# Dense table lookup in chunks of 8 by 16 keys: two selection passes per chunk in place of four

## The chip, the cores and the metric

One core of one Trainium2 chip runs the whole program in one launch. The metric is the device time in microseconds; the time before is the median of three runs.

## The reference, cut to what matters

Token embedding, attention and a product-key lookup with attention over it, for 2 sequences of 2,048 tokens, D = 64 features, 8 heads. In the lookup each head scores 64 + 64 half keys, takes the best 16 of each half, the best 16 of their sums, and adds up 16 of the head's 4,096 table rows with softmax weights:

```
q = (x @ Wq_pk).reshape(b, n, P, HEADS, DIM_KEY).transpose(2, 0, 1, 3, 4)
sim = jnp.einsum('pbnhd,pkhd->pbnhk', q, pk_keys)
scores, idx = jax.lax.top_k(sim, PK_TOPK)
idx0 = idx[0]
idx1 = idx[1] * NUM_KEYS
index = (idx0[..., :, None] + idx1[..., None, :]).reshape(b, n, HEADS, PK_TOPK * PK_TOPK)
score = (scores[0][..., :, None] + scores[1][..., None, :]).reshape(b, n, HEADS, PK_TOPK * PK_TOPK)
final_scores, pk_idx = jax.lax.top_k(score, FINAL_TOPK)
...
k = jnp.einsum('bnhk,bnhkd->bnhd', kv_scores, keys_table[ind])
v = jnp.einsum('bnhk,bnhkd->bnhd', kv_scores, values_table[ind])
```

## The kernel before

The 4,096 tokens are 32 tiles (`u`) of 128. For six of the eight heads GpSimd gathers the 16 chosen rows of every token from a merged key and value table in DRAM (`g`, step by step 12 calls of 8 gathers per tile); ScalarE scales them (`ga`) and TensorE adds them up (`gb`). The other two heads are done densely: for each of 32 chunks of 128 table rows, selection matmuls (`db`) spread the two half scores and the two half ranks over the chunk's rows, ScalarE takes the exponential, VectorE sets to zero what was not chosen, and a matmul with the table chunk (`dc`) adds up. The half scores are split into three bf16 parts (`du`), the ranks are a fourth (`rank`); `da` transposes the parts, so that the 128 rows hold 64 + 64 half keys. Attention of both kinds (`s`, `e`, `tr`, `pv`, `y`) runs on the same engines. Before anything is built, a simulated schedule (`arrange`) takes each step's planned length and buffers and fixes the order of every engine's instructions and the buffer that each step gets; five PSUM banks of the eight are shared in this way (two for scores, three, `X`, for all else).

Of the kernel before, what the change touches and what calls it, by code (L numbers as in the profile page):

```python
# [17 lines left out]
P = 128  # L18
# [32 lines left out]
def lm_block(nc, x, a_n, b_n, rule_transform, token_rules, proj_w, proj_b, key_m, query_m, vin_m,  # L51
# [16 lines left out]
    ND = 2  # L68
    NG = H - ND
    CHUNKS = HROWS // P  # L70
    HALF = TOPK // 2
    W = ND * P
# [17 lines left out]
    AT_ONCE = BANK // W if ND else 1  # L90
    DA = (4 + AT_ONCE - 1) // AT_ONCE if ND else 0
# [3 lines left out]
    assert H == 8 and D == 64 and NKEYS == D and NB == 2 and T == 16 and TOPK == 16 and HROWS == NKEYS * NKEYS and ND in (0, 2)  # L95
# [15 lines left out]
                PKS=1, RING=RING, E=NE, TAB=TAB_SLOTS, DT=1, ACC=1, RACC=1, ROW=1, M=NM, EMB=2, RULES=2)  # L111
# [5 lines left out]
    for u in range(U):  # L117
        n_blocks = blocks(u)
        for att in (1, 2):
# [6 lines left out]
            for p in range(PAIRS):  # L126
# [3 lines left out]
                for c in range(chunks(u)):  # L130
                    n = min(BLK, n_blocks - c * BLK)
                    needs = [("ACT", "qp", att, u)]
                    if att == 2:
                        needs += [("ACT", "gc", u, 2 * p), ("ACT", "gc", u, 2 * p + 1)] if 2 * p < NG else [("ACT", "k", u, p)]
# [56 lines left out]
        for n, length in enumerate(lengths):  # L191
            needs = [("DVE", "c", u, n - 1)] if n else [("ACT", "q2", u, 0), ("ACT", "q2", u, 1)]
            if n == 3 and ND and u:
                needs.append(("DVE", "du", u - 1))
            step(("DVE", "c", u, n), length, at + 0.02 + 0.01 * n, needs)
# [3 lines left out]
        for h in range(NG):  # L199
            step(("DVE", "row", u, h), 2.2, at + 0.31 + 0.05 * h, [("DVE", "row", u, h - 1) if h else ("DVE", "c", u, end)],  # L200
                 [], [("pks", u)] if h == NG - 1 and not ND else [])
        if ND:
            step(("DVE", "count", u), 1.6, at + 0.5, [("DVE", "row", u, NG - 1)])
            for d in range(ND):
                step(("DVE", "rank", u, d), 4.6, at + 0.6 + 0.05 * d,
                     [("DVE", "rank", u, d - 1) if d else ("DVE", "count", u)] + ([("PE", "da", u - 1, DA - 1)] if u and d == 0 else []),
                     [], [("pks", u)] if d == ND - 1 else [])
            step(("DVE", "du", u), 1.5, at + 0.7, [("DVE", "rank", u, ND - 1)])
            for n in range(DA):
                step(("PE", "da", u, n), 0.3, u, [("PE", "da", u, n - 1) if n else ("DVE", "du", u)], [("X", ("da", u, n))] + ([("DT", ("dT", u))] if n == 0 else []))  # L210
                step(("ACT", "da", u, n), 0.9, u, [("PE", "da", u, n)], [], [("da", u, n)])
            for c in range(CHUNKS):
                place = u + 0.05 + 0.028 * c
                load = ("SP", "tab", u, c)
                n = u * CHUNKS + c - TAB_SLOTS
                step(load, 0.1, place - 0.2, [("PE", "dc", n // CHUNKS, n % CHUNKS) if n >= 0 else ("ACT", "table", 2 * H - 1)], [("TAB", ("tab", u, c))], [], 4.0)
                needs = [("PE", "db", u, c - 1)] if c else [("ACT", "da", u, n) for n in range(DA)]
                step(("PE", "db", u, c), 0.03 + 0.218 * ND, place, needs,
                     [("X", ("db", u, c)), ("E", ("e", u, c))] + ([("ACC", ("acc", u))] if c == 0 else []),
                     [("dT", u)] if c == CHUNKS - 1 else [])  # L220
                step(("ACT", "db", u, c), 0.09 + 0.107 * ND, place, [("PE", "db", u, c)])
                step(("DVE", "db", u, c), 0.1 + 0.133 * ND, place, [("ACT", "db", u, c)], [], [("db", u, c)])
                step(("PE", "dc", u, c), 0.03 + 0.218 * ND, place, [("DVE", "db", u, c), load] + ([("PE", "dc", u, c - 1)] if c else []),
                     [], [("e", u, c), ("tab", u, c)])
            needs = [("PE", "dc", u, CHUNKS - 1), ("DVE", "wn", u)]
            if u:
                needs.append(("ACT", "k", u - 1, LAST))
            if u >= T:
                needs.append(("PE", "pv", 2, T - 1, LAST, halves(T - 1) - 1))
            step(("ACT", "dd", u), 0.1 + 0.25 * ND, u + 1.0, needs, [], [("acc", u)])  # L230

        for h in range(NG):
            for half in range(2):
                n = (u * NG + h) * 2 + half
                needs = [("DVE", "row", u, h)]
                if n == 0:
                    needs.append(("ACT", "table", 2 * H - 1))
                else:
                    needs.append(("POOL", "g", u, h, 0) if half else ("POOL", "g", u, h - 1, 1) if h else ("POOL", "g", u - 1, NG - 1, 1))
                step(("POOL", "g", u, h, half), 10.1, n, needs, [("G", ("g", n))], [], 0.1)  # L240
                for q in range(2):
                    needs = [("ACT", "ga", u, h, half, 0)] if q else [("POOL", "g", u, h, half), ("DVE", "wn", u)]
                    step(("ACT", "ga", u, h, half, q), 1.22, u + (h + 1) / NG, needs, [], [], 0.15 if q else 0.0)
            needs = [("ACT", "ga", u, h, 0, 1), ("ACT", "ga", u, h, 1, 1)]
            if u:
                needs.append(("ACT", "k", u - 1, h // 2))
            if u >= T:
                needs.append(("PE", "s", 2, T - 1, h // 2, chunks(T - 1) - 1))
            step(("PE", "gb", u, h), 1.8, u + (h + 1) / NG, needs, [("X", ("gb", u, h))],
                 [("g", (u * NG + h) * 2), ("g", (u * NG + h) * 2 + 1)] + ([("ring", u)] if h == NG - 1 and not ND else []))  # L250
            step(("ACT", "gc", u, h), 0.33, u + (h + 1) / NG, [("PE", "gb", u, h)], [], [("gb", u, h)])
        for pair in range(PAIRS):
            kv = [("ACT", "gc", u, h) if h < NG else ("ACT", "dd", u) for h in (2 * pair, 2 * pair + 1)]
            if pair:
                kv.append(("ACT", "k", u, pair - 1))
            if u >= T:
# [3 lines left out]
                 [("k", u, pair)] + ([("ring", u)] if pair == LAST and ND else []))  # L260
# [123 lines left out]
    with ExitStack() as ctx:  # L384
# [68 lines left out]
        if ND:  # L453
            k_rows = sb("k_rows", [P, 2 * D])
            sel = sb("sel", [P, CHUNKS, P], BF16)
            tab = sb("tab", [P, TAB_SLOTS, ND, 2 * D])
            below = sb("below", [P, ND, 2 * NKEYS])
            below3 = sb("below3", [P, 3, ND * 2 * NKEYS], BF16)
            taken = sb("taken", [P, ND, NC])
            codes = sb("codes", [P, ND, 2, TOPK], F16)  # L460
            counts = sb("counts", [P, ND, TOPK])
            ranks = sb("ranks", [P, ND, 2 * NKEYS], BF16)
            index2 = sb("index2", [P, 2, NKEYS], F16)
            rank_of = sb("rank_of", [P, TOPK])
            lift = sb("lift", [P, 1])
            dT = sb("dT", [P, 4, ND * P], BF16)
            E = sb("E", [P, NE, W])
            spare = sb("spare", [P, W])

# [40 lines left out]

        merges = [(which, h) for h in range(H) for which in range(2)]

        def merge_table(act, n):
# [3 lines left out]
            act.dma_start(kv_table[rows, at * D:(at + 1) * D], (keys_table, values_table)[which][rows, :]).then_inc(s_table, 16)  # L517
# [13 lines left out]
        with nc.Block() as setup:  # L531
# [25 lines left out]
            def _(pool):  # L557
# [19 lines left out]
                if ND:  # L577
                    nc.gpsimd.iota(rank_of[:], pattern=[[1, TOPK]], base=0, channel_multiplier=0,
                                   allow_small_or_imprecise_dtypes=True)
                    step(nc.gpsimd.iota(angular[:], pattern=[[32, NKEYS]], base=0, channel_multiplier=0,  # L580
                                        allow_small_or_imprecise_dtypes=True))
                    step(nc.gpsimd.tensor_scalar(index2[:, 0, :], angular[:], -float(TOPK), None, ALU.add))
                    step(nc.gpsimd.tensor_scalar(index2[:, 1, :], angular[:], 0.0, None, ALU.add))
                    nc.gpsimd.memset(lift[0:D, :], float(TOPK))
                    step(nc.gpsimd.memset(lift[D:P, :], 0.0))
# [60 lines left out]
            def _(dve):  # L646
# [29 lines left out]
                if ND:  # L676
# [6 lines left out]
                else:  # L683
                    dve.wait_ge(s_const, 1)
# [7 lines left out]
        with nc.Block() as block:  # L692

            @block.sync
            def _(sp):
# [3 lines left out]
                for _, what, *args in order["SP"]:  # L699
# [8 lines left out]
                    elif what == "tab":  # L708
                        u, c = args
                        n = u * CHUNKS + c  # L710
                        if n == 0:
                            sp.wait_ge(s_table, 16 * 2 * H)
# [651 lines left out]
```

## Time and profile before

| | |
|---|---|
| time, median of 3 (lowest to highest) | 4,583.27 us (4,581.92 to 4,585.09) |
| profiled execution: time, span | 4,588.69 us, 4,586.8 us |
| mean granted TensorE clock | 0.938 of full speed |
| TensorE matmul busy | 3,964.2 us, 86% |
| TensorE weight load busy | 2,715.4 us, 59% |
| VectorE busy | 3,308.1 us, 72% |
| ScalarE busy | 2,847.8 us, 62% |
| GpSimd busy | 3,152.4 us, 69% |
| chain that ended last | PE 32%, DVE 10%, ACT 5%, issue 2%, POOL 1% |

Busy times are unions: a matmul that runs while another does adds only what is not covered, so the busy time of a group divided by its count is below the mean length of one. PE is TensorE, PEld its weight loads, DVE VectorE, ACT ScalarE, POOL GpSimd. Register, semaphore and issue instructions are not counted as busy.

### The profile page before, as it was taken

How to read it: one execution, taken by the hardware profiler on the slowest of the kernel's cores; microseconds unless marked ns; L12 is line 12 of the kernel's file. 1: busy time of each engine (PE TensorE's matmuls, PEld its weight loads, DVE VectorE, ACT ScalarE, POOL GpSimd, SP SyncE). 2: the span in 40 equal slices, each digit the busy share in tenths (PEclk: the TensorE clock that was granted, in tenths of full speed). 3: DMA queues.
4: the chain of work that ended last, by engine and by line, in shares of the span. 5: the costliest groups of instructions: out<-in, count | busy, mean ns of one | idle time of the engine just before them, and what ended most of it. 6: DMA issues, size and time to landing. Idle time of an engine off the chain costs nothing.

```text
span 4586.8 us, 91460 instructions
## 1 busy us (share of the span) xinstructions
PE 3964.2 (86%) x30281; PEld 2715.4 (59%) x30281; DVE 3308.1 (72%) x13584; ACT 2847.8 (62%) x7546; POOL 3152.4 (69%) x3189
## 2 busy tenths in 40 slices
PE   5677979899998989888898888898999988898898
PEld 2365656666665656555655666665666665566665
DVE  5888698868877577567768668887787746855733
ACT  1354756566766666665665666666677666676665
POOL 7477777777777677654744777777677777777670
PEclk8788989999998999999999999998999999999999
DMA  9143333323333222221322333332233332222230
GB/s 202 39 113 101 92 83 94 104 74 81 89 86 91 79 69 77 68 67 55 86 62 62 93 96 87 91 97 81 74 91 83 96 83 67 67 79 76 77 86 6
DMA packets 513432, 378.98 MB, mean 83 GB/s; under 512 B 198852, under 2 KB 461124, under 8 KB 512964
## 3 DMA queue, kind: packets, MB, share of 16 engines
q0 software_dynamic: 101376, 203.64, 17.0%
q1 hardware_dynamic: 345796, 152.71, 11.9%
q10 hardware_dynamic: 65792, 16.78, 1.6%
q8 instruction: 247, 4.05, 0.4%
q14 instruction: 221, 1.81, 0.1%
HBM read 370.21 MB, written 19.41 MB: 85 GB/s over the span
## 4 chain that ended last, share of the span: by engine, by line
PE 32%; DVE 10%; ACT 5%; issue 2%; POOL 1%; DMA 0%; DVEq 0%; ACTq 0%; POOLq 0%
PE bank L954 6%; PE bank L929 6%; PE bank L939 6%; PE bank L1061 4%; PE bank L1031 3%; PE bank L1050 3%; ACT SS L773 2%; DVE SS L1228 2%; ACT G L839 1%; PE bank L994 1%; POOL G L748 1%; ACT PT L779 1%; DVE E L1337 1%; PE bank L1051 1%; DVE ranks L1321 1%
## 5 line engine op out<-in xcount | busy, mean ns | idle before, releaser
L748 POOL DMA_INDIRECT G<-kv_table,row_u x3072 | 3051.6, 993 | 1287.4 <-issue 892.1
L839 ACT ACTIVATE G<-G,weight 128x128 f32<-128x128 f32 x3072 | 971.9, 394 | 60.2 <-DMA G<-kv_table,row_u 59.9
L779 ACT COPY PT<-bank 128x512 f32<-128x512 f32 (+1 forms) x1152 | 636.5, 558 | 468.5 <-PE bank L939 459.8
L1061 PE MATMUL bank<-tab,E 128*128 128x128 f32 x4096 | 714.7, 301 | 123.1 <-DVE E L1337 122.3
L939 PE MATMUL bank<-ident,SS 128*128 128x128 f32 x4352 | 717.3, 288 | 89.5 <-ACT PT L779 37.2
L1061 PEld LDWEIGHTS bank<-tab,E 128*128 128x128 f32 x4096 | 572.2, 202 | 291.3 <-issue 284.6
L939 PEld LDWEIGHTS bank<-ident,SS 128*128 128x128 f32 x4352 | 507.9, 146 | 315.4 <-issue 153.7
L773 ACT ACTIVATE SS<-SS,least 128x384 f32<-128x384 f32 (+15 forms) x512 | 610.7, 1196 | 102.3 <-DVE least L1228 101.7
L1337 DVE SCALAR_TENSOR_TENSOR E<-bank,E 128x256 f32<-128x256 f32 x1024 | 417.9, 420 | 322.9 <-ACT E L865 308.5
L1228 DVE CUSTOM_DVE_ANT_0 SS<-bank,causal,least 128x512 f32<-128x512 f32 (+3 forms) x768 | 468.6, 648 | 251.8 <-PE bank L929 243.4
L865 ACT ACTIVATE E<-bank 128x256 f32<-128x256 f32 x1024 | 379.7, 381 | 419.9 <-PE bank L1051 414.4
L1050 PE MATMUL bank<-dT,sel 128*128 128x256 bf16 x3072 | 524.5, 282 | 40.4 <-DVE total L1245 10.9
L1228 DVE CUSTOM_DVE_ANT_0 SS<-bank,causal 128x512 f32<-128x512 f32 (+3 forms) x512 | 306.9, 637 | 261.2 <-PE bank L929 258.7
L1031 PE MATMUL bank<-ident,G 128*128 128x128 f32 x3072 | 411.5, 292 | 58.8 <-DVE E L1337 35.6
L1031 PEld LDWEIGHTS bank<-ident,G 128*128 128x128 f32 x3072 | 372.5, 151 | 107.8 <-issue 76.8
L929 PE MATMUL bank<-x1T,q 64*128 64x512 f32 (+3 forms) x1280 | 340.1, 604 | 70.5 <-DVE least L1228 67.8
L954 PE MATMUL bank<-PT,v 128*64 128x128 f32 x4352 | 371.0, 291 | 28.1 <-ACT PT L779 27.7
L929 PE MATMUL bank<-k2T,q 64*128 64x512 f32 (+3 forms) x1280 | 334.1, 598 | 63.2 <-DVE least L1228 62.9
L954 PE MATMUL bank<-PT,x 128*64 128x128 f32 x4352 | 369.3, 289 | 12.7 <-ACT PT L779 12.4
L1050 PEld LDWEIGHTS bank<-dT,sel 128*128 128x128 bf16 x3072 | 267.4, 101 | 182.0 <-issue 79.0
L1265 DVE SCALAR_TENSOR_TENSOR masked<-rule_row,base 128x512 f32<-128x512 f32 x400 | 271.1, 689 | 126.8 <-PE bank L994 116.6
L954 PEld LDWEIGHTS bank<-PT,v 128*64 128x64 f32 x4352 | 233.4, 139 | 160.7 <-issue 90.0
(193 smaller groups left out, 4696.7 us busy)
## 6 DMA issues: line engine op xcount, KB each, us to landing
tab<-kv_table SPq DMA_DIRECT2D x1024, 128.0 KB
G<-kv_table,row_u POOLq DMA_INDIRECT x3072
rule_buf<-in_L_tok_rule_transform SPq DMA_DIRECT2D x160, 80.0 KB
kv_table<-in_L_ffn_keys_table ACTq DMA_DIRECT2D x8, 1024.0 KB
kv_table<-in_L_ffn_values_table ACTq DMA_DIRECT2D x8, 1024.0 KB
emb_kept<-SS SPq DMA_DIRECT2D x6, 258.0 KB, 3.4
emb<-emb_kept SPq DMA_DIRECT2D x6, 258.0 KB, 2.7
out_rows<-obuf SPq DMA_DIRECT2D x32, 32.0 KB
```

Of the source, the lines that this page charges most:

```text
L748: pool.indirect_dma_start(G[:, n % SLOTS, r, :], None, kv_table, bass.IndirectOffsetOnAxis(ap=row_u[:, u % RING, c:c + 1], axis=0),).then_ ...
L773: nc.scalar.activation(p, p, ACT.Exp, bias=least[:, at, e, chunks(g[1]) - 1:chunks(g[1])], scale=-1.0, accum_out=sums[:, at, e:e + 1]).the ...
L779: nc.scalar.copy(PT[:, slot["pt", *g, j], 0:width], X[slot["tr", *g, j]][:, 0:width]).then_inc(s_xa, 1)
L839: last = nc.scalar.mul(G[:, n % SLOTS, r, :], G[:, n % SLOTS, r, :], weight[:, u % RING, h, at:at + 1])
L929: last = nc.tensor.matmul(XS[e][:, 0:n], q, keys, start=True, stop=True)
L939: last = nc.tensor.transpose(dst[:, (2 * i + e) * P:(2 * i + e + 1) * P], SS[:, at:at + P], ident[:])
L954: last = nc.tensor.matmul(Z[e * D:(e + 1) * D, 0:P], v, PT[:, at, (2 * i + e) * P:(2 * i + e + 1) * P], start=t == 0, stop=t == blocks(u) - 1)
L1031: last = nc.tensor.matmul(dst[:, 0:P], G[:, n % SLOTS, r % HALF, :], ident[:], start=r == 0, stop=r == TOPK - 1, is_transpose=True)
L1050: nc.tensor.matmul(dst[:, 0:W], sel[:, c, :], dT[:, part, :], start=part == 1, stop=part == 3)
L1061: last = nc.tensor.matmul(ACC[:, cols], E[:, n % NE, cols], tab[:, n % TAB_SLOTS, d, :], start=c == 0 and d == 0, stop=c == CHUNKS - 1, sk ...
L1228: V.tensor_tensor_reduce(SS[:, at:at + n * P], XS[e][:, 0:n * P], add, -1.0, least[:, k, e, c - 1:c] if c else -LOWEST, ALU.add, ALU.min, ...
L1337: V.scalar_tensor_tensor(e, X[slot["db", u, c]][:, W:2 * W], 0.0, e, ALU.max, ALU.min).then_inc(s_xv, 1)
```

## The change

Both sides' four parts (three bf16 parts of the half scores and the rank) are put together in the 128 rows of one operand: 16 first half keys by 4 parts, and 16 second half keys by 4 parts. A chunk is 16 first by 8 second half keys, so one pass against a constant selection matrix gives the sum of the scores and one the sum of the ranks. The parts are transposed in groups of 16 keys and 64 rows (`da`, eight times per tile), each group of four chunks with its own slot of `dT`. The selection matrices are four constants made by GpSimd. The merged table's rows are put in the order of the chunks, and the gathers' row numbers follow it. The code also gets a switch (`FEW`, here 0) for more dense heads, which leaves the heads as they were.

```diff
-    ND = 2
-    NG = H - ND
+    FEW = 0
+    dense = lambda u: (2, 3) if u % T < FEW else (3,)
+    NG = H - 2
+    ng = lambda u: 2 * dense(u)[0]
...
+    AT_ONCE = BANK // W
+    DA = CHUNKS // (2 * AT_ONCE)
+    ROW_SPAN = HROWS // 4
+    SRC = 3
+    NDT = 3
...
-                PKS=1, RING=RING, E=NE, TAB=TAB_SLOTS, DT=1, ACC=1, RACC=1, ROW=1, M=NM, EMB=2, RULES=2)
+                PKS=1, RING=RING, E=NE, TAB=TAB_SLOTS, DT=NDT, SRC=SRC, ACC=1, RACC=1, ROW=1, M=NM, EMB=2, RULES=2)
...
-            for n in range(DA):
-                step(("PE", "da", u, n), 0.3, u, [("PE", "da", u, n - 1) if n else ("DVE", "du", u)], [("X", ("da", u, n))] + ([("DT", ("dT", u))] if n == 0 else []))
-                step(("ACT", "da", u, n), 0.9, u, [("PE", "da", u, n)], [], [("da", u, n)])
...
+                place = u + 0.05 + 0.9 * (share + c / CHUNKS / len(dense(u)))
+                if c % 4 == 0:
+                    n = c // 4
+                    step(("PE", "da", u, pair, n), 0.22, place - 0.05, [("PE", "da", u, pair, n - 1) if n else last],
+                         [("X", ("da", u, pair, n)), ("DT", ("dT", u, pair, n))], [("src", u, pair)] if n == DA - 1 else [])
+                    step(("ACT", "da", u, pair, n), 0.5, place - 0.05, [("PE", "da", u, pair, n)], [], [("da", u, pair, n)])
...
-                step(("PE", "db", u, c), 0.03 + 0.218 * ND, place, needs,
+                step(("PE", "db", u, pair, c), 0.24, place, needs,
...
-            act.dma_start(kv_table[rows, at * D:(at + 1) * D], (keys_table, values_table)[which][rows, :]).then_inc(s_table, 16)
+            dst = kv_table[rows, at * D:(at + 1) * D].rearrange("(a b c) f -> a b c f", a=4, b=NKEYS)
+            src = (keys_table, values_table)[which][rows, :].rearrange("(b a c) f -> a b c f", b=NKEYS, a=4)
+            for a in range(4):
+                act.dma_start(dst[a], src[a]).then_inc(s_table, 16)
...
-                if ND:
-                    dve.wait_ge(s_const, 1)
-                    shape = [D, 2 * CHUNKS, NKEYS]
-                    nc.vector.tensor_copy(sel[0:D, :, :].rearrange("p c (r i) -> p (c r) i", r=2),
-                                          ident[0:D, 0:D].unsqueeze(1).to_broadcast(shape))
-                    nc.vector.tensor_copy(sel[D:P, :, :].rearrange("p c (r i) -> p (c r) i", r=2),
-                                          ident[D:P, D:P].unsqueeze(2).to_broadcast(shape)).then_inc(s_sel, 1)
...
+                nc.gpsimd.memset(sel[:], 0.0).then_inc(s_sel, 1)
+                pool.wait_ge(s_sel, 1)
+                made = 1
+                for part in range(4):
+                    for second in range(2):
+                        for side in range(2):
+                            dst = sel[:, part // 3, second, :].rearrange("p (b a) -> p b a", a=TOPK)
+                            nc.gpsimd.affine_select(out=dst, in_=dst, compare_op=ALU.not_equal, fill=1.0,
+                                                    base=-(side * D + part * TOPK + side * second * 8),
+                                                    pattern=[[-1, 8], [0, TOPK]] if side else [[0, 8], [-1, TOPK]],
+                                                    channel_multiplier=1).then_inc(s_sel, 1)
+                            made += 1
+                            pool.wait_ge(s_sel, made)
...
-                        first, end = n * AT_ONCE, min(4, (n + 1) * AT_ONCE)
-                        if first == 0:
-                            last = nc.scalar.activation(dT[:, 0, :], src[:, 0:W], ACT.Identity, bias=lift[:, 0:1], scale=-1.0)
-                            first = 1
-                        if first < end:
-                            last = nc.scalar.copy(dT[:, first:end, :], src[:, first % AT_ONCE * W:(first % AT_ONCE + end - first) * W]
-                                                  .rearrange("p (n w) -> p n w", w=W))
-                        last.then_inc(s_xa, 1)
+                        act.wait_ge(s_x, no["PE", "da", *args])
+                        nc.scalar.copy(dT[:, slot["dT", *args], :], X[slot["da", *args]][:, :]).then_inc(s_xa, 1)
...
-                        for k in range(n * AT_ONCE, min(4, (n + 1) * AT_ONCE)):
-                            for d in range(ND):
-                                at = k % AT_ONCE * W + d * P
-                                last = nc.tensor.matmul(dst[:, at:at + P], ranks[:, d, :] if k == 0 else below3[:, k - 1, d * P:(d + 1) * P],
-                                                        ident_bf[:], start=True, stop=True)
+                        for k in range(AT_ONCE):
+                            for e in range(2):
+                                at = k * W + e * P
+                                for side, group in enumerate((n // 2, 4 + n % 2 * 2 + k)):
+                                    last = nc.tensor.matmul(dst[side * D:(side + 1) * D, at:at + P], src_parts[:, slot["src", u, pair], e, group, :],
+                                                            ident_bf[:], start=True, stop=True)
...
-                        for part in range(1, 4):
-                            nc.tensor.matmul(dst[:, 0:W], sel[:, c, :], dT[:, part, :], start=part == 1, stop=part == 3)
-                        nc.tensor.matmul(dst[:, W:2 * W], sel[:, c, :], dT[:, 0, :], start=True, stop=True).then_inc(s_x, 1)
+                        parts = dT[:, slot["dT", u, pair, c // 4], c // 2 % 2 * W:(c // 2 % 2 + 1) * W]
+                        nc.tensor.matmul(dst[:, 0:W], sel[:, 0, c % 2, :], parts, start=True, stop=True)
+                        nc.tensor.matmul(dst[:, W:2 * W], sel[:, 1, c % 2, :], parts, start=True, stop=True).then_inc(s_x, 1)
...
+                            link(V.tensor_scalar(group0[:, 0:n, :], si[:, 0:n, :], 4, None, ALU.logical_shift_right))
+                            link(V.scalar_tensor_tensor(irow[:, 0:n, :], group0[:, 0:n, :], float(ROW_SPAN - TOPK), si[:, 0:n, :],
+                                                        ALU.mult, ALU.add))
...
+                        exact = below[:, 2 * pair - 4:2 * pair - 2, :].rearrange("p h (g k) -> p h g k", k=TOPK)
+                        rest = spare[:].rearrange("p (h g k) -> p h g k", h=2, k=TOPK)
+                        part = [src_parts[:, slot["src", u, pair], :, :, n * TOPK:(n + 1) * TOPK] for n in range(3)]
+                        for h in range(2):
+                            last = V.tensor_copy(part[0][:, h], exact[:, h])
...
-                        V.scalar_tensor_tensor(e, X[slot["db", u, c]][:, W:2 * W], 0.0, e, ALU.max, ALU.min).then_inc(s_xv, 1)
+                        e = E[:, (run[u, pair] * CHUNKS + c) % NE, :]
+                        V.scalar_tensor_tensor(e, X[slot["db", u, pair, c]][:, W:2 * W], float(TOPK), e, ALU.is_lt, ALU.mult).then_inc(s_xv, 1)
```

## Rows read from the trace of the kernel before

**Rows 1.** Groups by line, TensorE: count, busy us, mean ns, idle before, releasers.

```profile
L1061 PE MATMUL bank<-tab,E 128*128 128x128 f32 x4096 | 714.7, 301 | 123.1 <-DVE E L1337 122.3
L1050 PE MATMUL bank<-dT,sel 128*128 128x256 bf16 x3072 | 524.5, 282 | 40.4 <-DVE total L1245 10.9 <-ACT PT L779 7.7 <-DVE obuf L1249 4.7
...
L954 PE MATMUL bank<-PT,v 128*64 128x128 f32 x4352 | 371.0, 291 | 28.1 <-ACT PT L779 27.7
...
L1051 PE MATMUL bank<-dT,sel 128*128 128x256 bf16 x1024 | 286.3, 280 | 0.0
...
L1041 PE MATMUL bank<-ident_bf,below 128*128 128x128 bf16 x192 | 21.8, 227 | 2.7 <-ACT pks L824 2.6
```

**Rows 2.** Tile dT: ScalarE's copies, duration ns least, median, most.

```profile
L859 ACT CAST dT<-bank x64: 352/482/632, 223.6 to 4357.8; 128x256 bf16<-128x256 f32 x32, 128x512 bf16<-128x512 f32 x32
```

**Rows 3.** Waits of GpSimd: us in total, times, longest us.

```profile
POOL G L748 <- issue: 892.1, 2888, 1.9
POOL G L748 <- PE bank L1031: 159.8, 52, 93.8
```

More of the change, by code:

```diff
@@ L67, in lm_block @@
     GROUPS = U // GT
-    ND = 2
-    NG = H - ND
+    FEW = 0
+    dense = lambda u: (2, 3) if u % T < FEW else (3,)
+    NG = H - 2
+    ng = lambda u: 2 * dense(u)[0]
+    heads_of = [(u, h) for u in range(U) for h in range(ng(u))]
+    nth = {head: n for n, head in enumerate(heads_of)}
+    first_half = lambda u, h: 2 * nth[u, h]
+    runs = [(u, pair) for u in range(U) for pair in dense(u)]
+    run = {key: n for n, key in enumerate(runs)}
     CHUNKS = HROWS // P
     HALF = TOPK // 2
-    W = ND * P
+    W = 2 * P
+    AT_ONCE = BANK // W
[3 more added lines that the diff above has]
+    NDT = 3
     SLOTS = 4
@@ new lines, in lm_block @@
+        for h in range(ng(u)):
+            step(("DVE", "row", u, h), 2.2, at + 0.31 + 0.05 * h, [("DVE", "row", u, h - 1) if h else ("DVE", "c", u, end)])
+        step(("DVE", "count", u), 0.5 + 0.55 * (H - ng(u)), at + 0.5, [("DVE", "row", u, ng(u) - 1)])
+        last = ("DVE", "count", u)
+        for pair in dense(u):
+            m = run[u, pair]
+            step(("DVE", "du", u, pair), 1.5, at + 0.6, [last], [("SRC", ("src", u, pair))])
+            last = ("DVE", "du", u, pair)
+            for h in (2 * pair, 2 * pair + 1):
+                step(("DVE", "rank", u, h), 4.6, at + 0.6 + 0.05 * (h - ng(u)), [last], [], [("pks", u)] if h == H - 1 else [])
+                last = ("DVE", "rank", u, h)
+            share = (pair - dense(u)[0]) / len(dense(u))
+            for c in range(CHUNKS):
+                place = u + 0.05 + 0.9 * (share + c / CHUNKS / len(dense(u)))
[4 more added lines that the diff above has]
+                    step(("ACT", "da", u, pair, n), 0.5, place - 0.05, [("PE", "da", u, pair, n)], [], [("da", u, pair, n)])
+                load = ("SP", "tab", u, pair, c)
+                n = m * CHUNKS + c - TAB_SLOTS
+                step(load, 0.1, place - 0.2, [("PE", "dc", *runs[n // CHUNKS], n % CHUNKS) if n >= 0 else ("ACT", "table", 2 * H - 1)], [("TAB", ("tab", u, pair, c))], [], 4.0)
+                needs = [("PE", "db", u, pair, c - 1)] if c else []
+                if c % 4 == 0:
+                    needs.append(("ACT", "da", u, pair, c // 4))
+                step(("PE", "db", u, pair, c), 0.24, place, needs,
+                     [("X", ("db", u, pair, c)), ("E", ("e", u, pair, c))] + ([("ACC", ("acc", u, pair))] if c == 0 else []),
+                     [("dT", u, pair, c // 4)] if c % 4 == 3 else [])
+                step(("ACT", "db", u, pair, c), 0.3, place, [("PE", "db", u, pair, c)])
+                step(("DVE", "db", u, pair, c), 0.37, place, [("ACT", "db", u, pair, c)], [], [("db", u, pair, c)])
+                step(("PE", "dc", u, pair, c), 0.5, place, [("DVE", "db", u, pair, c), load] + ([("PE", "dc", u, pair, c - 1)] if c else []),
+                     [], [("e", u, pair, c), ("tab", u, pair, c)])
+            needs = [("PE", "dc", u, pair, CHUNKS - 1), ("DVE", "wn", u)]
+            if m:
+                needs.append(("ACT", "k", *runs[m - 1]))
@@ L228, in lm_block @@
             if u >= T:
-                needs.append(("PE", "pv", 2, T - 1, LAST, halves(T - 1) - 1))
-            step(("ACT", "dd", u), 0.1 + 0.25 * ND, u + 1.0, needs, [], [("acc", u)])
-        for h in range(NG):
+                needs.append(("PE", "pv", 2, T - 1, pair, halves(T - 1) - 1))
+            step(("ACT", "dd", u, pair), 0.6, u + 1.0, needs, [], [("acc", u, pair)])
+        for h in range(ng(u)):
             for half in range(2):
-                n = (u * NG + h) * 2 + half
+                n = first_half(u, h) + half
@@ L242, in lm_block @@
                     needs = [("ACT", "ga", u, h, half, 0)] if q else [("POOL", "g", u, h, half), ("DVE", "wn", u)]
-                    step(("ACT", "ga", u, h, half, q), 1.22, u + (h + 1) / NG, needs, [], [], 0.15 if q else 0.0)
+                    step(("ACT", "ga", u, h, half, q), 1.22, u + (h + 1) / ng(u), needs, [], [], 0.15 if q else 0.0)
             needs = [("ACT", "ga", u, h, 0, 1), ("ACT", "ga", u, h, 1, 1)]
-            if u:
-                needs.append(("ACT", "k", u - 1, h // 2))
+            before = max((v for v in range(u) if h < ng(v)), default=None)
+            if before is not None:
+                needs.append(("ACT", "k", before, h // 2))
             if u >= T:
                 needs.append(("PE", "s", 2, T - 1, h // 2, chunks(T - 1) - 1))
-            step(("PE", "gb", u, h), 1.8, u + (h + 1) / NG, needs, [("X", ("gb", u, h))],
-                 [("g", (u * NG + h) * 2), ("g", (u * NG + h) * 2 + 1)] + ([("ring", u)] if h == NG - 1 and not ND else []))
-            step(("ACT", "gc", u, h), 0.33, u + (h + 1) / NG, [("PE", "gb", u, h)], [], [("gb", u, h)])
+            step(("PE", "gb", u, h), 1.8, u + (h + 1) / ng(u), needs, [("X", ("gb", u, h))],
+                 [("g", first_half(u, h)), ("g", first_half(u, h) + 1)])
+            step(("ACT", "gc", u, h), 0.33, u + (h + 1) / ng(u), [("PE", "gb", u, h)], [], [("gb", u, h)])
         for pair in range(PAIRS):
-            kv = [("ACT", "gc", u, h) if h < NG else ("ACT", "dd", u) for h in (2 * pair, 2 * pair + 1)]
+            kv = [("ACT", "dd", u, pair)] if pair in dense(u) else [("ACT", "gc", u, h) for h in (2 * pair, 2 * pair + 1)]
             if pair:
@@ L259, in lm_block @@
             step(("ACT", "k", u, pair), 0.18, u + 1.05, [("PE", "k", u, pair)], [],
-                 [("k", u, pair)] + ([("ring", u)] if pair == LAST and ND else []))
+                 [("k", u, pair)] + ([("ring", u)] if pair == LAST else []))
     for g in range(GROUPS):
@@ L754, in _ @@
                 for n in range(SLOTS):
-                    pool.wait_ge(s_g[n], 16 * HALF * len(range(n, U * NG * 2, SLOTS)))
+                    pool.wait_ge(s_g[n], 16 * HALF * len(range(n, 2 * len(heads_of), SLOTS)))
             @block.scalar
@@ L870, in _ @@
                         if u >= T:
-                            act.wait_ge(s_pv, no["PE", "pv", 2, T - 1, LAST, halves(T - 1) - 1])
-                        for d in range(ND):
-                            src, scale = ACC[:, d * P:(d + 1) * P], rz[:, u % RING, NG + d:NG + d + 1]
-                            nc.scalar.mul(v2[:, u % T, NG + d, :], src[:, D:2 * D], scale)
-                            last = nc.scalar.mul(k_rows[:, d * D:(d + 1) * D], src[:, 0:D], scale)
+                            act.wait_ge(s_pv, no["PE", "pv", 2, T - 1, pair, halves(T - 1) - 1])
@@ L880, in _ @@
                         src = X[slot["k", u, pair]]
-                        if 2 * pair >= NG:
+                        if pair in dense(u):
                             nc.scalar.copy(k2T[:, pair, u % T * P:(u % T + 1) * P], src[:, 0:P]).then_inc(s_xa, 1)
@@ L1034, in _ @@
                     elif what == "da":
-                        u, n = args
-                        pe.wait_ge(s_split, u + 1)
-                        dst = free_bank("da", u, n)
-                        for k in range(n * AT_ONCE, min(4, (n + 1) * AT_ONCE)):
-                            for d in range(ND):
-                                at = k % AT_ONCE * W + d * P
-                                last = nc.tensor.matmul(dst[:, at:at + P], ranks[:, d, :] if k == 0 else below3[:, k - 1, d * P:(d + 1) * P],
-                                                        ident_bf[:], start=True, stop=True)
+                        u, pair, n = args
@@ new lines, in _ @@
+                        pe.wait_ge(s_split, run[u, pair] + 1)
+                        dst = free_bank("da", u, pair, n)
+                        for k in range(AT_ONCE):
+                            for e in range(2):
+                                at = k * W + e * P
+                                for side, group in enumerate((n // 2, 4 + n % 2 * 2 + k)):
+                                    last = nc.tensor.matmul(dst[side * D:(side + 1) * D, at:at + P], src_parts[:, slot["src", u, pair], e, group, :],
+                                                            ident_bf[:], start=True, stop=True)
@@ L1043, in _ @@
                         last.then_inc(s_x, 1)
                     elif what == "db":
-                        u, c = args
-                        if c == 0:
-                            pe.wait_ge(s_xa, max(no["ACT", "da", u, n] for n in range(DA)))
-                        dst = free_bank("db", u, c)
-                        for part in range(1, 4):
-                            nc.tensor.matmul(dst[:, 0:W], sel[:, c, :], dT[:, part, :], start=part == 1, stop=part == 3)
-                        nc.tensor.matmul(dst[:, W:2 * W], sel[:, c, :], dT[:, 0, :], start=True, stop=True).then_inc(s_x, 1)
+                        u, pair, c = args
@@ new lines, in _ @@
+                        if c == 0 and run[u, pair] == 0:
+                            pe.wait_ge(s_sel, 17)
+                        if c % 4 == 0:
+                            pe.wait_ge(s_xa, no["ACT", "da", u, pair, c // 4])
+                        dst = free_bank("db", u, pair, c)
+                        parts = dT[:, slot["dT", u, pair, c // 4], c // 2 % 2 * W:(c // 2 % 2 + 1) * W]
+                        nc.tensor.matmul(dst[:, 0:W], sel[:, 0, c % 2, :], parts, start=True, stop=True)
+                        nc.tensor.matmul(dst[:, W:2 * W], sel[:, 1, c % 2, :], parts, start=True, stop=True).then_inc(s_x, 1)
@@ L1052, in _ @@
                     elif what == "dc":
-                        u, c = args
-                        n = u * CHUNKS + c
+                        u, pair, c = args
+                        n = run[u, pair] * CHUNKS + c
                         pe.wait_ge(s_tab[n % TAB_SLOTS], 16 * (n // TAB_SLOTS + 1))
-                        if c == 0 and u:
-                            pe.wait_ge(s_dd, u)
-                        pe.wait_ge(s_xv, no["DVE", "db", u, c])
-                        for d in range(ND):
-                            cols = slice(d * P, (d + 1) * P)
-                            last = nc.tensor.matmul(ACC[:, cols], E[:, n % NE, cols], tab[:, n % TAB_SLOTS, d, :],
-                                                    start=c == 0 and d == 0, stop=c == CHUNKS - 1, skip_group_check=True)
+                        if c == 0 and run[u, pair]:
+                            pe.wait_ge(s_dd, run[u, pair])
@@ L1063, in _ @@
+                        pe.wait_ge(s_xv, no["DVE", "db", u, pair, c])
+                        for e in range(2):
+                            cols = slice(e * P, (e + 1) * P)
+                            last = nc.tensor.matmul(ACC[:, cols], E[:, n % NE, cols], tab[:, n % TAB_SLOTS, e, :],
+                                                    start=c == 0 and e == 0, stop=c == CHUNKS - 1, skip_group_check=True)
                         last.then_inc(s_dense, 1)
@@ L1065, in _ @@
                         u, pair = args
-                        for h in (2 * pair, 2 * pair + 1):
-                            if h < NG:
-                                pe.wait_ge(s_xa, no["ACT", "gc", u, h])
-                            else:
-                                pe.wait_ge(s_dd, u + 1)
+                        if pair in dense(u):
+                            pe.wait_ge(s_dd, run[u, pair] + 1)
+                        else:
+                            pe.wait_ge(s_xa, max(no["ACT", "gc", u, h] for h in (2 * pair, 2 * pair + 1)))
                         dst = free_bank("k", u, pair)
-                        nc.tensor.transpose(dst[:, 0:P], vT[:, pair, :] if 2 * pair < NG else k_rows[:], ident[:]).then_inc(s_x, 1)
+                        nc.tensor.transpose(dst[:, 0:P], k_rows[:] if pair in dense(u) else vT[:, pair, :], ident[:]).then_inc(s_x, 1)
             @block.vector
@@ L1133, in choice @@
                 def choice(u, step):
+                    n = ng(u)
                     w = weight[:, u % RING, :, :]
@@ L1189, in choice @@
                         ranks8 = slice(0, 8) if step == 19 else slice(8, 16)
-                        for h in range(NG):
+                        for h in range(n):
                             last = V.max_index(fpos[:, h, ranks8], fv[:, h, ranks8], cand[:, h, :])
-                        for h in range(H) if step == 19 else range(NG, H):
+                        for h in range(H) if step == 19 else range(n, H):
                             last = V.match_replace(cand[:, h, :], fv[:, h, ranks8], cand[:, h, :], LOWEST)
@@ L1301, in _ @@
                         V.tensor_copy(row_u[:, u % RING, h * TOPK:(h + 1) * TOPK], fcode[:, h, :]).then_inc(s_row, 1)
-                        if h == NG - 1 and not ND:
-                            nc.vector.sem_inc(s_pk, 1)
                     elif what == "count":
-                        link(V.tensor_scalar(taken[:], cand[:, NG:H, :], LOWEST, None, ALU.is_equal))
-                        for a, rows, n, at in RUNS:
-                            last = V.tensor_reduce(counts[:, :, a:a + rows],
-                                                   taken[:, :, at:at + rows * n].rearrange("p h (a b) -> p h a b", b=n), AX, ALU.add)
@@ new lines, in _ @@
+                        for a, rows, wide, at in RUNS:
+                            last = V.tensor_reduce(counts[:, own, a:a + rows],
+                                                   taken[:, own, at:at + rows * wide].rearrange("p h (a b) -> p h a b", b=wide), AX, ALU.add)
+                        link(last)
+                        V.scalar_tensor_tensor(codes[:, own, 0, :], si[:, n:H, :], 32.0, counts[:, own, :], ALU.mult, ALU.subtract)
+                        link(V.scalar_tensor_tensor(codes[:, own, 1, :], si[:, H + n:NP, :], 32.0,
+                                                    rank_of[:].unsqueeze(1).to_broadcast([P, H - n, TOPK]), ALU.mult, ALU.add))
+                    elif what == "du":
+                        u, pair = args
+                        if given["src", u, pair]:
+                            dve.wait_ge(s_x, no[given["src", u, pair]])
+                        exact = below[:, 2 * pair - 4:2 * pair - 2, :].rearrange("p h (g k) -> p h g k", k=TOPK)
[3 more added lines that the diff above has]
+                            last = V.tensor_copy(part[0][:, h], exact[:, h])
+                        link(last)
+                        for h in range(2):
+                            last = V.tensor_tensor(rest[:, h], exact[:, h], part[0][:, h], ALU.subtract)
+                        link(last)
+                        for h in range(2):
+                            last = V.tensor_copy(part[1][:, h], rest[:, h])
+                        link(last)
+                        for h in range(2):
+                            last = V.tensor_tensor(part[2][:, h], rest[:, h], part[1][:, h], ALU.subtract)
+                        link(last)
```

204 lines of the change are left out of this document (85 added, 119 removed).

## The prediction

> TensorE bounds the kernel where the change acts: it is busy 86% of the span and about 90% of the middle, with the dense head pair's chunks running beside attention all the way. GpSimd stands close behind.
>
> Removed: per chunk four 256-column selection passes become two. The 3,072 accumulating passes and the 1,024 rank passes together keep TensorE busy 810.8 us [rows 1], 171 ns for each pass that another follows. Two fewer in 1,024 chunks is about 350 us.
>
> Added: the parts must be transposed in 16-row groups, 64 small matmuls per token tile in place of 8, so 2,048 in place of 256. A 128-column one costs 114 to 121 ns of busy time now [rows 1]. The new ones fill half of the output rows each, alternating; such pairs in attention's value product cost 85 ns each where full-width ones of dense lookup cost 174 ns [rows 1], so I expect 60 to 120 ns: 90 to 215 us more. Net, TensorE loses 135 to 260 us of work, near 200.
>
> ScalarE must empty eight 512-wide banks per tile instead of two, at about 0.6 us each, the longest of the present copies [rows 2]; some 3.4 us per tile, about 110 us in all, on an engine 62% busy. The work on VectorE grows by a microsecond per tile for the split parts and the group numbers. Sixteen more selects at the start of GpSimd, each waited for, delay the embedding by perhaps 8 us.
>
> Not all of the net reaches the end. GpSimd's gathers are 3,052 us of work and 892 us of issue time, and only some 390 us of its waits, much of it for TensorE to free a gather buffer, can shrink [rows 3]; the waits of TensorE for VectorE's selected chunks stay. I take two thirds of 200 us, less the start: about 130 us.
>
> It ends slower if the small transposes and their bank traffic, planned at 0.22 us a group where the rows say 0.5 to 1 us, hold attention's banks so long that the ordering goes wrong: about 4,640 us.
>
> I predict 4,450 us, range 4,350 to 4,550; faster 78%, within 0.2% 5%, slower 17%.

## The result, and the profile after

The changed kernel takes 4,660.11 us, median of four runs (4,652.33 to 4,661.88), beside 4,584.18 us for the kernel before (4,581.92 to 4,589.94): a ratio of 1.016, 95% interval 1.0143 to 1.0178. It is 1.6% slower, clear of the interval.

The page of the profile after, its line of busy times and the granted TensorE clock in forty slices:

```profile
span 4650.5 us, 91791 instructions
...
PE 3892.0 (84%) x30025; PEld 2607.4 (56%) x30025; DVE 3326.1 (72%) x13774; ACT 2943.0 (63%) x7706; POOL 3170.3 (68%) x3204
...
PEclk9788989899999999998899898999999988999899
```

The groups of TensorE after, by line and shape (count, busy us, mean ns, idle before, releasers). They answer to [rows 1]:

```profile
L1079 PE MATMUL bank<-tab,E 128*128 128x128 f32 x4096 | 742.2, 308 | 144.1 <-DVE E L1372 142.2
...
L969 PE MATMUL bank<-PT,v 128*64 128x128 f32 x4352 | 376.2, 293 | 36.2 <-ACT PT L801 35.6
...
L1068 PE MATMUL bank<-dT,sel 128*128 128x256 bf16 x1024 | 294.3, 288 | 68.3 <-ACT dT L874 21.3 <-DVE total L1265 16.0 <-DVE obuf L1269 14.1
L1069 PE MATMUL bank<-dT,sel 128*128 128x256 bf16 x1024 | 288.9, 283 | 0.0
...
L1057 PE MATMUL bank<-ident_bf,src_parts 128*64 128x128 bf16 x2048 | 111.2, 234 | 4.1 <-ACT vT L871 2.6 <-DVE total L1265 1.2 <-ACT dT L874 0.3
```

One group of before that belongs beside the last, the transposes of the ranks:

```profile
L1041 PE MATMUL bank<-ident_bf,ranks 128*128 128x128 bf16 x64 | 9.2, 226 | 6.5 <-DVE below L1332 3.8 <-ACT q L765 2.6
```

The copies of tile dT after (least, median, most ns), which answer to [rows 2], and the waits of GpSimd after, which answer to [rows 3]:

```profile
L874 ACT CAST dT<-bank x256: 561/586/657, 233.9 to 4495.0; 128x512 bf16<-128x512 f32 x128
```

```profile
POOL G L770 <- issue: 900.4, 2888, 1.9
POOL G L770 <- PE bank L1046: 225.0, 50, 109.0
```

How to read them. The two lines of selection passes overlap in time, and so do the two groups of old transposes, so adding up their rows counts some time twice. Counted once, the passes kept TensorE busy for 636.7 us before and 411.5 us after: 225.2 us less. The transposes rose from 25.7 us to 111.2 us: 85.5 us more. TensorE has 139.6 us less to do, but its busy time fell by only 72.2 us (3,964.2 to 3,892.0): about 67 us came back in the other groups, the lookup with the table chunk (L1061 before, L1079 after) for one at 742.2 us in place of 714.7, while the mean granted clock fell from 0.938 to 0.918. Its idle time, span less busy, rose from 622.6 to 758.5 us: 135.9 us more. That is the whole account: 135.9 less 72.2 is the span's growth of 63.7 us. ScalarE's copies for the regrouping keep it busy for 149.1 us where it was 41.4 us.

The waits of TensorE grew where VectorE's selected chunk E is what it waits for, also ahead of attention's transposes and of the gathered heads' sums, which do not read E: they take one of the three shared banks that a chunk holds until VectorE has made E from it. The waits after (us in total, times, longest us):

```profile
PE bank L1079 <- DVE E L1372: 142.2, 108, 5.3
PE bank L944 <- DVE least L1248: 117.0, 101, 5.1
...
PE bank L954 <- DVE E L1372: 43.0, 29, 8.6
...
PE bank L1046 <- DVE E L1372: 42.6, 16, 4.9
...
PE bank L1068 <- ACT dT L874: 21.3, 29, 2.6
...
PE bank L976 <- DVE E L1372: 20.2, 11, 4.5
```

The same kinds of wait before:

```profile
PE bank L929 <- DVE least L1228: 130.7, 99, 5.9
PE bank L1061 <- DVE E L1337: 122.3, 113, 4.0
...
PE bank L1031 <- DVE E L1337: 35.6, 15, 4.9
PE bank L939 <- DVE E L1337: 20.1, 19, 4.3
...
PE bank L961 <- DVE E L1337: 6.0, 6, 2.1
...
PE bank L1050 <- ACT dT L859: 4.6, 3, 3.1
```

Over all lines, the waits put down to E grew from 184.4 to 248.9 us, and those put down to ScalarE's copies of dT from 9.1 to 44.3 us; the waits of the score matmuls for VectorE (`least`) fell a little.

What such a wait does to the clock shows in a stretch of the timeline of after (start us, length us, engine, line, operation):

```profile
4232.03 1.13 PE L944 MATMUL bank<-x1T,q 64*128 64x512 f32 x4
4233.09 0.28 PE L1068 MATMUL bank<-dT,sel 128*128 128x256 bf16 x1
4233.21 0.27 PE L1069 MATMUL bank<-dT,sel 128*128 128x256 bf16 x1
4235.52 0.28 PE L1068 MATMUL bank<-dT,sel 128*128 128x256 bf16 x1 [2.04 <-DVE total L1265]
4235.64 0.33 PE L1069 MATMUL bank<-dT,sel 128*128 128x256 bf16 x1
4236.99 2.08 PE L944 MATMUL bank<-x1T,q 64*128 64x512 f32 x4 [1.01 <-DVE least L1248]
```

Four score matmuls of the same shape take 1.13 us ahead of the two waits and 2.08 us behind them. The granted clock is 1.00 from 4,232.0 to 4,233.2 us and 0.50 from 4,237.0 to 4,239.1 us: the lower of the two levels, 1.2 in place of 2.4 GHz.

### The profile page after: what moved, and what is told of

Read it like the earlier page. It is cut to its first block, busy times and chain, and to the rows that moved or that the text cites. A ratio compares the mean times of both kernels' runs of the same rounds, so it can differ in the third digit from the quotient of the medians.

```text
span 4650.5 us, 91791 instructions
## 1 busy us (share of the span) xinstructions
PE 3892.0 (84%) x30025; PEld 2607.4 (56%) x30025; DVE 3326.1 (72%) x13774; ACT 2943.0 (63%) x7706; POOL 3170.3 (68%) x3204
## 4 chain that ended last, share of the span: by engine, by line
PE 38%; DVE 14%; ACT 8%; issue 3%; POOL 1%; DMA 0%; DVEq 0%; ACTq 0%; POOLq 0%
PE bank L969 7%; PE bank L944 7%; PE bank L954 7%; PE bank L1079 6%; PE bank L1046 4%; ACT SS L795 4%; DVE SS L1248 3%; ACT G L861 2%; PE bank L1009 2%; PE bank L1068 1%; POOL G L770 1%; DVE E L1372 1%; DVE src_parts L1359 1%; DVE pks L1356 1%; ACT PT L801 1%
## 5 line engine op out<-in xcount | busy, mean ns | idle before, releaser
L1079 PE MATMUL bank<-tab,E 128*128 128x128 f32 x4096 | 742.2, 308 | 144.1 <-DVE E L1372 142.2
L1079 PEld LDWEIGHTS bank<-tab,E 128*128 128x128 f32 x4096 | 593.7, 209 | 314.6 <-issue 304.8
L795 ACT ACTIVATE SS<-SS,least 128x896 f32<-128x896 f32 (+15 forms) x512 | 611.0, 1197 | 109.6 <-DVE least L1248 108.4
L1046 PE MATMUL bank<-ident,G 128*128 128x128 f32 x3072 | 428.4, 300 | 73.7 <-DVE E L1372 42.6
L1046 PEld LDWEIGHTS bank<-ident,G 128*128 128x128 f32 x3072 | 387.8, 156 | 126.0 <-issue 89.0
L1068 PE MATMUL bank<-dT,sel 128*128 128x256 bf16 x1024 | 294.3, 288 | 68.3 <-ACT dT L874 21.3
L969 PEld LDWEIGHTS bank<-PT,x 128*64 128x64 f32 x4352 | 235.3, 139 | 146.7 <-issue 87.7
```

The source lines that it names most:

```text
L795: nc.scalar.activation(p, p, ACT.Exp, bias=least[:, at, e, chunks(g[1]) - 1:chunks(g[1])], scale=-1.0, accum_out=sums[:, at, e:e + 1]).the ...
L969: last = nc.tensor.matmul(Z[e * D:(e + 1) * D, 0:P], v, PT[:, at, (2 * i + e) * P:(2 * i + e + 1) * P], start=t == 0, stop=t == blocks(u) - 1)
L1046: last = nc.tensor.matmul(dst[:, 0:P], G[:, n % SLOTS, r % HALF, :], ident[:], start=r == 0, stop=r == TOPK - 1, is_transpose=True)
L1079: last = nc.tensor.matmul(ACC[:, cols], E[:, n % NE, cols], tab[:, n % TAB_SLOTS, e, :], start=c == 0 and e == 0, stop=c == CHUNKS - 1, sk ...
```

## The experiments

All ratios are to the kernel before, run on the same chip beside them.

**Two passes left out, old order.**

```diff
-                        for part in range(1, 4):
-                            nc.tensor.matmul(dst[:, 0:W], sel[:, c, :], dT[:, part, :], start=part == 1, stop=part == 3)
+                        nc.tensor.matmul(dst[:, 0:W], sel[:, c, :], dT[:, 1, :], start=True, stop=True)
```

> The kernel before with two of its three score passes per chunk left out (the second and third bf16 part of the scores are not added), every engine's order and all else as before: the saving alone, without the new transposes, copies and order. TensorE loses about 227 us of work. Theory G (GpSimd's gathers pace the light tiles, and TensorE's saved time turns into waiting there): only the nine or so heavy tiles gain, some 7 us each, so about 4,520 us (4,490 to 4,560). Rival P (TensorE sets the pace, and what the change adds eats the saving): 4,360 to 4,430 us.

Measured: 4,532.49 us, ratio 0.9869 (0.9852 to 0.9885). Its page and its selection groups (as above):

```profile
span 4531.5 us, 87364 instructions
...
PE 3818.4 (84%) x28233; PEld 2560.7 (57%) x28233; DVE 3302.6 (73%) x13584; ACT 2839.9 (63%) x7546; POOL 3155.9 (70%) x3189
```

```profile
L1049 PE MATMUL bank<-dT,sel 128*128 128x256 bf16 x1024 | 294.6, 289 | 55.0 <-DVE total L1244 16.7 <-ACT PT L779 8.5 <-DVE obuf L1248 6.6
L1050 PE MATMUL bank<-dT,sel 128*128 128x256 bf16 x1024 | 289.6, 284 | 0.0
```

Counted once, the passes' busy time fell from 636.7 to 410.4 us, by 226.3 us, and the span by 55.3 us: a quarter. TensorE's busy time fell by 145.8 us only, so some 80 us came back in other groups (granted clock 0.920), and idle time rose by 90.5 us. The 4,360 to 4,430 us of rival P are missed. The time fits theory G, but the next pair shows that its reason is wrong.

**Half of the gathers left out, in both kernels.**

```diff
-                        for r in range(HALF):
+                        for r in range(HALF // 2):
...
-                        act.wait_ge(s_g[n % SLOTS], 16 * HALF * (n // SLOTS + 1))
+                        act.wait_ge(s_g[n % SLOTS], 16 * HALF // 2 * (n // SLOTS + 1))
```

> The kernel before with 4 of every 8 gathers left out (half of the gathered rows stay zero; all other work, order and waits as before), so that GpSimd needs some 62 us per tile in place of 124. Theory G: the light tiles lose their pacer and fall from about 128 us to what TensorE needs, about 115 us; the kernel to 4,250 to 4,350 us. Rival P: GpSimd was not in the way, the kernel stays within 60 us of 4,584 us.

> The changed kernel with the same 4 of every 8 gathers left out. Theory G: without the gathers' pace the removed passes count, and it beats the kernel before with half of its gathers by 60 to 150 us. Rival P: what was added (64 small transposes, eight wide copies, banks, the new order) is what costs, and it is as much slower than its pair, 40 to 100 us, as with all gathers.

Measured: the kernel before 4,578.52 us, ratio 0.9975 (0.9964 to 0.9986); the changed one 4,632.88 us, ratio 1.009 (1.0073 to 1.0107). The page of the kernel before with half of its gathers:

```profile
span 4572.8 us, 89925 instructions
...
PE 3955.3 (86%) x30281; PEld 2707.3 (59%) x30281; DVE 3309.0 (72%) x13585; ACT 2848.3 (62%) x7546; POOL 1631.6 (36%) x1653
```

GpSimd's work was nearly halved and the time moved by 0.25%. Theory G falls: the gathers do not set the pace. Without them the change still costs over 1%.

**The old merge.**

```diff
-            for a in range(4):
-                act.dma_start(dst[a], src[a]).then_inc(s_table, 16)
+            act.dma_start(kv_table[rows, at * D:(at + 1) * D], (keys_table, values_table)[which][rows, :]).then_inc(s_table, 16)
```

> The changed kernel with the table merged as before, in 16 transfers of whole heads in place of 64 of quarters (the rows stay in the old order, so wrong rows are looked up; the number and the size of the reads is the same). If the first gather comes 12 us later than before because the 64 issues hold up ScalarE's first steps, it starts within 3 us of 182 us again and the kernel ends at about 4,648 us. If the selection constants that GpSimd makes hold it up, the first gather stays at 194 us and the time at 4,660 us.

Measured: 4,651.43 us, ratio 1.0135 (1.0115 to 1.0154), whose interval overlaps that of the change. The first gather started at 188.12 us (194.06 after, 181.86 before): half of the late start is gone, so neither of the two outcomes named came alone. The rule row on ScalarE came at 43.66 us, as before (43.86), where it had come at 51.67 us behind the first 20 of the 64 issues. The other half is the selects'. GpSimd's second set of embedding gathers starts at 38.44 us (39.00 after, 30.15 before); SyncE, which waits for a later set of them, sends the next transfers of rules from 75.44 us (67.84 before); and TensorE waits 9.79 us, until 82.22 us, for rules. At the end the merge's issues are a small part of the loss, 8.7 us by the medians, within the noise.

**The regrouping's work cut, and its copies alone.**

```diff
-                        for k in range(AT_ONCE):
-                            for e in range(2):
+                        for k in range(1):
+                            for e in range(1):
...
-                                for side, group in enumerate((n // 2, 4 + n % 2 * 2 + k)):
+                                for side, group in ((0, n // 2),):
...
-                        nc.scalar.copy(dT[:, slot["dT", *args], :], X[slot["da", *args]][:, :]).then_inc(s_xa, 1)
+                        nc.scalar.copy(dT[0:D, slot["dT", *args], 0:1], X[slot["da", *args]][0:D, 0:1]).then_inc(s_xa, 1)
```

> The changed kernel with the work of the regrouping cut to almost nothing in its place: of the 8 small transposes of each of the 256 groups only one is done, and of the copy of 512 columns to bf16 only one column; order, banks and waits stay (the chunks then work on zeros in place of the parts). The gathers' pace was refuted as the cause by halving them, so two theories are left for why the change ends 70 us above the kernel before although TensorE lost 147 us of work. Theory W (the regrouping's work and the time it holds a bank): without it the time comes near the 4,532 us of the old order with two passes left out, plus 9 us for the merge: 4,520 to 4,560 us. Theory O (the new order of the engines, planned with shorter chunks): it stays above 4,610 us.

> The changed kernel with only the regrouping's copies on ScalarE cut, from 512 columns to one (from 0.59 us to about 0.2 us each); all 2,048 small transposes are done, and order, banks and waits stay (the chunks work on zeros). If within theory W ScalarE's copies are the cost, it comes within 25 us of the kernel with both cut; if TensorE's transposes are, within 25 us of 4,660 us; theory O expects no more than 20 us of change from 4,660 us.

Measured: with both cut 4,631.88 us, ratio 1.0093 (1.0077 to 1.011); with only the copies cut 4,642.78 us, ratio 1.0114 (1.0097 to 1.0131). The page with both cut, and what is left of the regrouping on the two engines:

```profile
span 4634.5 us, 88208 instructions
...
PE 3877.5 (84%) x28233; PEld 2586.1 (56%) x28233; DVE 3326.2 (72%) x13775; ACT 2831.7 (61%) x7706; POOL 3170.6 (68%) x3204
```

```profile
L1058 PE MATMUL bank<-ident_bf,src_parts 128*64 128x128 bf16 x256 | 62.8, 247 | 3.4 <-ACT vT L872 1.9 <-DVE total L1266 1.3
```

```profile
L875 ACT CAST dT<-bank 64x1 bf16<-64x1 f32 x256 | 37.8, 151 | 66.5 <-PE bank L1058 65.3
```

Theory W holds for 0.7% (1.016 over 1.0093) at most; the rest stays, as theory O said. The run with only the copies cut lies within every bound that was named for it, so it does not tell the copies from the transposes. This kernel runs as many matmuls (28,233) as the one with two passes left out in the old order, and takes 1.0227 times as long (1.0093 over 0.9869): some 100 us for the new order, with the merge, VectorE's new row numbers and the banks and hand-overs of the regrouping, which it keeps.

**The order alone.** For both kernels, the planner's time from one engine to the next:

```diff
-    def step(name, length, place, needs=(), takes=(), gives=(), landing=0.15):
+    def step(name, length, place, needs=(), takes=(), gives=(), landing=0.35):
```

> The changed kernel with the same steps, data and buffers, of which only the order on the engines and the buffer that each step gets differ: the schedule that fixes them is planned with 0.35 us from the end of a step to the start of one on another engine that needs it, in place of 0.15 us. Theory O (the order that the planner happened to give the changed kernel costs the time): the time moves by far more than the 28 us that all of the regrouping's work is worth, to 4,480 to 4,580 us. Rival B (the 256 regroupings hold shared banks and hand over between two engines, whatever the order): it stays within 30 us of 4,660 us.

> The kernel before, planned with 0.35 us in place of 0.15 us in the same way. Theory O in its strong form (the new steps are worth the saved passes, and only the order ate it): the kernel before gains less than the changed one, and ends 20 to 100 us above it. If the change is worth nothing in any order, the kernel before ends level with it or below.

Measured: the changed kernel 4,632.33 us, ratio 1.0095 (1.0078 to 1.0113); the kernel before 4,587.50 us, ratio 1.0004 (0.9994 to 1.0013). Another order takes 0.6% off the changed kernel, 28 us: just within what rival B allowed, and outside the 4,480 to 4,580 us of theory O; the kernel before stays level. In this order TensorE's waits put down to E came to 176.5 us, below the 184.4 us of the kernel before, yet its idle time stayed at 731.2 us (4,629.9 less 3,898.7): other waits took their place. The strong form of theory O, that a better order frees the saving, is not borne out.

And, for the kernel before, the new planned lengths of a chunk, with its instructions unchanged:

```diff
-                step(("PE", "db", u, c), 0.03 + 0.218 * ND, place, needs,
+                step(("PE", "db", u, c), 0.24, place, needs,
...
-                step(("PE", "dc", u, c), 0.03 + 0.218 * ND, place, [("DVE", "db", u, c), load] + ([("PE", "dc", u, c - 1)] if c else []),
+                step(("PE", "dc", u, c), 0.5, place, [("DVE", "db", u, c), load] + ([("PE", "dc", u, c - 1)] if c else []),
```

> The kernel before with the planned lengths of a chunk's steps as the change has them (0.24 us for the selection passes in place of 0.47 us, 0.50 us for the lookup in place of 0.47 us); it still does all four passes. If planning short chunks is what spoils the order, it slows by 40 us or more, to above 4,625 us; if the order's effect comes from elsewhere (the regrouping steps in the plan, or chance), it stays within 25 us of 4,590 us.

Measured: 4,686.70 us, ratio 1.0212 (1.0186 to 1.0238).

```profile
span 4685.7 us, 91418 instructions
...
PE 4006.4 (86%) x30281; PEld 2740.7 (58%) x30281; DVE 3307.7 (71%) x13584; ACT 2852.2 (61%) x7546; POOL 3171.2 (68%) x3189
```

The same 30,281 matmuls, in another order, cost 100 us: 42 us more busy time (granted clock 0.929 in place of 0.938) and 57 us more idle time. Two planned lengths do as much as all that separates the changed kernel with its regrouping cut from the old order with two passes left out. It does not prove that they act in the same way there: here the planned 0.24 us stands for four passes, in the changed kernel for two.

## Why the prediction was wrong

The forecast was 4,450 us, faster; the time is 4,660 us, 1.6% slower.

**The main cause.** In both kernels most of what TensorE is spared comes back, as waiting for other in-order engines and for shared banks and as busy time at a lower clock, and in the order that the change gave it this goes worse: TensorE's idle time grew from 622.6 to 758.5 us while it had 139.6 us less to do. With the two passes left out and the old order kept, the kernel took 4,532.49 us, 1.3% less. With the change's own order and its regrouping's work cut to almost nothing, it took 4,631.88 us, 0.9% more. So the new order, with the banks and hand-overs that the regrouping keeps in it and with the new merge, costs 2.3%; the regrouping's work adds the last 0.7%. That an order alone can cost so much is shown on the kernel before: with two planned lengths changed and the same instructions it took 4,686.70 us, 2.1% more.

**"Two thirds of the net reaches the end."** This is the step that failed. Even in the old order only a quarter of the 226.3 us arrived, 55.3 us: about 80 us came back as busy time in other matmuls, at a lower clock, and 90.5 us as idle time. In the changed kernel nothing arrived: of 139.6 us about 67 came back as busy time, and idle time grew by 135.9 us. An estimate from the granted clocks: 0.938 over 4,586.8 us is 569 us at 1.2 GHz, 0.918 over 4,650.5 us is 763 us. These 194 us more at half speed, 84% of them busy, would cost about 80 us, enough for what came back. The Trainium skill, TensorE: Matmul & The Clock Gate, section HAM oscillation, tells of the same pattern where matmuls wait for a DMA: the burst behind each wait starts at the low clock. The trace agrees for waits on VectorE: score matmuls of 1.13 us at a granted clock of 1.00 take 2.08 us at 0.50 behind two waits of 2.04 and 1.01 us.

**"Two fewer passes is about 350 us."** Wrong in size: 225.2 us, 110 ns a pass. I divided a group's busy time by its count, 171 ns. A run of three passes keeps TensorE busy for 0.51 us in that group, which is two distances between starts and one whole matmul of 0.28 us. In the trace the pass behind such a run starts 0.33 us after the run does, 0.11 us a pass, and removing a pass removes only that distance. The sum of 810.8 us also counted the overlap of its two groups twice; counted once it is 636.7 us.

**"The small transposes cost 90 to 215 us more."** Wrong in size, and cheaper than the range: 85.5 us, 54 ns each (111.2 us over 2,048). The net of 139.6 us lay inside the 135 to 260 us given, since two errors met.

**"ScalarE gets 110 us more."** Right: 107.7 us (149.1 less 41.4). With the copies cut to one column, and all transposes done, the kernel came to 4,642.78 us from 4,660.11: off the path for the most part.

**"Sixteen selects delay the embedding by perhaps 8 us."** Right as far as it goes, but only half of the start's delay. The first gather came 12 us later (194.06 for 181.86 us). The selects hold GpSimd's second set of embedding gathers back from 30.15 to 39.00 us. With the table merged in 16 transfers again and the selects kept, the first gather came at 188.12 us, still 6 us late: the transfers of rules on SyncE, which stand behind such gathers, went out at 75.44 us for 67.84, and TensorE waited 9.79 us for one. The other half is a cost that the forecast left out: ScalarE issues the merge's 64 transfers, and its first embedding steps stood behind 20 of them.

**"GpSimd's gathers stand close behind."** They do not bind. With half of the gathers left out the kernel before took 0.9975 of its time, though its gathers and their issue fill 3,944 us of the span.

**The way out that was named.** The sentence on the slower side gave 4,640 us and the ordering as the reason, from steps planned shorter than they run. The time was near, and the order is what the runs point to; but the small transposes and copies themselves were worth only 0.7%, and the planned lengths that were tried and cost 100 us were those of a chunk's passes and lookup, not those of the transposes.

**What stays open.** How the 2.3% splits between chance in the order, the regrouping's 256 bank hand-overs that any order must place (64 before), and the new merge, which alone is worth some 9 us, within the noise. Another plan of the changed kernel took 4,632.33 us, so one better order exists, and it does not free the saving; the kernel before, planned in the same way, stayed at 1.0004. The changed kernel with the old planned chunk lengths was not run.

## What to carry to other kernels

Where several engines run 60 to 86% busy in a fixed order, work taken from the busiest is not time taken from the end: leave the work out with the order kept first, and see what that alone is worth (here a quarter of 226 us). Where a planner fixes the order, a change of the planned lengths is a change of its own, and has to be timed by itself: here it cost 100 us with the same instructions. Price a pass in a run of back-to-back matmuls by the distance between starts (here 0.11 us), not by the group's busy time over its count (0.17 us), and count groups that overlap once.

## What the runs showed of the hardware that was not expected

- Transposes of 64 output rows that alternate between the two halves cost 54 ns each (111.2 us over 2,048), where full-width ones cost 100 ns (25.7 us over 256). The Trainium skill, TensorEngine Tiling (Array Packing), section Theoretical Speedup, gives up to 2 times for a dimension of 64 or less. This pair shows 1.85, within it, though the two numbers come from runs of different lengths.
- With less work for TensorE its mean granted clock was lower: 0.920 in place of 0.938 with two passes left out and nothing else changed.
- Halving the number of indirect gathers, from 3,072 to 1,536, moved a kernel in which GpSimd is 69% busy by 0.25%.
